# Recurrence stage of a transformer layer: another order of du and delta, and constants loaded in the stage before

## The diff under test

mixer_in loads mixer_scan's constants and stores B and C to memory before it ends; the identity is loaded once for all three stages. At the start of mixer_scan VectorE makes the first two deltas, the first two du and two of the first eight diagonals, and ScalarE makes the other six during the first tile; GpSimd made all of these. TensorE turns du (step 4) and makes the next delta (step 5, was 6) ahead of the sums of that step. ScalarE copies du out in step 5 (was 6), and does Abs, Relu and Exp of the coming delta in step 7, so that only Ln stands alone in step 1. finish and close, which add the skip and apply the gate, pass their value through y_ps instead of u. The buffer of the B rows, now also mixer_in's for raw weights, takes w_out piece by piece during the last tile, and experts starts from it.

```diff
-        wi_raw = st.sb("wi_raw", [P, 2, KC, BANK])
+        wi_raw = rows[:].rearrange("p (s k) n -> p s k n", s=2)
...
-                    for dst, src in ((bi, b_in), (wc, w_conv), (bc, b_conv), (wx, w_x)):
+                    for dst, src in ((bi, b_in), (wc, w_conv), (bc, b_conv), (wx, w_x)) + to_load[1]:
...
+            sp.wait_ge(xd_out, G)
+            sp.dma_start(bc_scratch, xd[DTR:XD, :]).then_inc(a_in, 16)
+            sp.wait_ge(a_in, 64)
...
-        abs_no = lambda t: 2 * t + 1 if t < 2 else 4 * t + 1
-        relu_no = lambda t: 2 * t + 2 if t < 2 else 4 * t + 2
-        exp_no = lambda t: 5 + t if t < 2 else 4 * t + 3
-        log_no = lambda t: 7 + t if t < 2 else 4 * t + 4
+        abs_no = lambda t: 2 * t + 1 if t < 2 else 4 * t - 1
+        relu_no = lambda t: 4 * t
+        exp_no = lambda t: 2 * t + 2 if t < 2 else 4 * t + 1
+        log_no = lambda t: 5 + t if t < 2 else 4 * t + 2
+
+        finish_no = lambda t: 2 * t + 1
+        close_no = lambda t: 2 * t + 2
+        EARLY = 2
+
+        diag_no = lambda k: BG * (k + 1 - EARLY)
...
         @block.sync
         def _(sp):
-            sp.dma_start(bc_scratch, xd[DTR:XD, :]).then_inc(bc_out, 16)
-            for dst, src in ((wd[0:DTR, :], w_dt), (a_neg[:], a_log), (dsk[:], d_skip), (ident[:], ident_dram)):
-                sp.dma_start(dst, src).then_inc(w_in, 16)
-            sp.wait_ge(bc_out, 16)
             for g in range(G):
                 cols = slice(g * BANK, (g + 1) * BANK)
                 for n in range(N):
@@ -931,6 +932,10 @@
                           .then_inc(row_in[n // 4], 16)
                     sp.dma_start(c_row[:, n, :], bc_scratch[N + n, cols].partition_broadcast(P))\
                       .then_inc(row_in[n // 4], 16)
+            for k in range(PAIRS):
+                sp.wait_ge(even_driven, PAIRS * (TILES - 1) + k + 1)
+                sp.dma_start(rows[:, k, :], w_out[:, k, :]).then_inc(w_out_in, 16)
+            sp.wait_ge(w_out_in, 16 * PAIRS)
...
-            pool.wait_ge(w_in, 64)
-            pool.wait_ge(b_turned_out, 1)
-            for k in range(PAIRS):
-                nc.gpsimd.tensor_tensor(diag[:, k], ident[:].unsqueeze(1).to_broadcast([P, BG, L]),
-                                        b_turned[:, 0:BG, 2 * k + 1].unsqueeze(2).to_broadcast([P, BG, L]),
-                                        ALU.mult).then_inc(diag_out, 1)
-            add_delta(0)
-            make_du(0)
             for t, k, q in steps[:2]:
                 drive_even(t, k, q)
             for t, k, q in steps:
                 weigh_odd(t, k, q)
-                if k == 2 and t + 1 < TILES:
+                if k == 2 and 1 <= t < TILES - 1:
                     add_delta(t + 1)
-                if k == 3 and t + 1 < TILES:
+                if k == 3 and 1 <= t < TILES - 1:
                     make_du(t + 1)
                 if q + 2 < len(steps):
                     drive_even(*steps[q + 2])
...
-            def empty_delta(t):
+            def size_delta(t):
                 act.wait_ge(d_made, t + 1)
                 if t >= 3:
                     act.wait_ge(du_out, t - 2)
                 nc.scalar.activation(delta[:, t % 3], y_ps[:, (t + 1) % 2 if t >= 2 else t, :], ACT.Abs).then_inc(soft_out, 1)
-                if t >= 2:
+
+            def relu_delta(t):
+                if t >= 4:
                     act.wait_ge(delta_out, t - 1)
-                nc.scalar.activation(relu[:, t % 2], y_ps[:, (t + 1) % 2 if t >= 2 else t, :], ACT.Relu).then_inc(soft_out, 1)
+                nc.scalar.activation(relu[:, t % 2], y_ps[:, (t + 1) % 2, :], ACT.Relu).then_inc(soft_out, 1)
...
-            def make_diagonal(k):
-
-                act.wait_ge(odd_driven, PAIRS * (DT - 1) + k + 1)
+            def make_diagonal(k, g):
+
+                if g:
+                    act.wait_ge(odd_driven, PAIRS * (DT - 1) + k + 1)
                 for b in range(BG):
                     nc.scalar.activation(diag[:, k, b], ident[:], ACT.Copy,
-                                         scale=b_turned[:, BG + b, 2 * k + 1:2 * k + 2]).then_inc(diag_out, 1)
-
-            for step in (empty_delta, exp_delta, log_delta):
-                for t in range(2):
-                    step(t)
+                                         scale=b_turned[:, BG * g + b, 2 * k + 1:2 * k + 2]).then_inc(diag_out, 1)
+
+            for t in range(2):
+                size_delta(t)
+                exp_delta(t)
+            for t in range(2):
+                log_delta(t)
             act.wait_ge(a_ready, 2)
             act.wait_ge(zeroed, 3)
...
+                if t == 0 and k + EARLY < PAIRS:
+                    make_diagonal(k + EARLY, 0)
                 if k == 1 and 1 <= t < TILES - 1:
-                    exp_delta(t + 1)
                     log_delta(t + 1)
-                if k == 6 and t + 1 < TILES:
+                if k == 5 and t + 1 < TILES:
                     empty_du(t + 1)
                 if k == 7 and t + 2 < TILES:
-                    empty_delta(t + 2)
+                    size_delta(t + 2)
+                    relu_delta(t + 2)
+                    exp_delta(t + 2)
                 if 2 <= q - PAIRS * (DT - 1) < 2 + PAIRS:
-                    make_diagonal(q - PAIRS * (DT - 1) - 2)
+                    make_diagonal(q - PAIRS * (DT - 1) - 2, 1)
...
+            def first_delta(t):
+                dve.wait_ge(soft_out, log_no(t))
+                dve.scalar_tensor_tensor(out=delta[:, t], in0=y_ps[:, t, :], scalar=0.0, in1=delta[:, t], op0=ALU.max,
+                                         op1=ALU.add).then_inc(delta_out, 1)
+
+            def first_du(t):
+                dve.wait_ge(delta_out, t + 1)
+                dve.tensor_tensor(du[:, t], delta[:, t], u[:, t, cols_of(t)], ALU.mult).then_inc(du_out, 1)
+
+            def first_diagonal(k):
+                dve.tensor_tensor(diag[:, k], ident[:].unsqueeze(1).to_broadcast([P, BG, L]),
+                                  b_turned[:, 0:BG, 2 * k + 1].unsqueeze(2).to_broadcast([P, BG, L]),
+                                  ALU.mult).then_inc(early_diag, 1)
+
+            dve.wait_ge(b_turned_out, 1)
+            first_diagonal(0)
+            first_delta(0)
+            first_du(0)
+            first_diagonal(1)
+            first_delta(1)
+            first_du(1)
...
-                dve.scalar_tensor_tensor(out=u[:, d, cols_of(t)], in0=u[:, d, cols_of(t)], scalar=dsk[:, d:d + 1],
+                dve.scalar_tensor_tensor(out=y_ps[:, t % 2, :], in0=u[:, d, cols_of(t)], scalar=dsk[:, d:d + 1],
                                          in1=y_ps[:, t % 2, :], op0=ALU.mult, op1=ALU.add).then_inc(skipped, 1)
 
             def close(t):
                 d = t % DT
-                dve.wait_ge(skipped, t + 1)
-                dve.tensor_tensor(u[:, d, cols_of(t)], u[:, d, cols_of(t)], gate[:, d, cols_of(t)], ALU.mult)
+                dve.wait_ge(skipped, finish_no(t))
+                dve.tensor_tensor(u[:, d, cols_of(t)], y_ps[:, t % 2, :], gate[:, d, cols_of(t)], ALU.mult)\
+                   .then_inc(skipped, 1)
...
-                    pe.wait_ge(skipped, t - 1)
+                    pe.wait_ge(skipped, close_no(t - 2))
                 else:
-                    pe.wait_ge(soft_out, relu_no(t))
+                    pe.wait_ge(delta_out, t + 1)
...
-                pe.wait_ge(diag_out, k + 1 if t < DT else PAIRS + BG * (k + 1))
+                if t < DT and k < EARLY:
+                    pe.wait_ge(early_diag, k + 1)
+                else:
+                    pe.wait_ge(diag_out, diag_no(k) if t < DT else diag_no(PAIRS - 1) + BG * (k + 1))
...
-                    pe.wait_ge(soft_out, relu_no(min(t + 1, TILES - 1)))
+                    if t:
+                        pe.wait_ge(soft_out, exp_no(min(t + 1, TILES - 1)))
...
+                if k == 4 and t + 1 < TILES:
+                    turn_du(t + 1)
+                if k == 5 and t + 2 < TILES:
+                    pe.wait_ge(du_t_out, t + 2)
+                    make_delta(t + 2, (t + 1) % 2)
                 add_even(t, k, q)
                 if q >= 1:
                     add_odd(*steps[q - 1])
-                if k == 4 and t + 1 < TILES:
-                    turn_du(t + 1)
-                if k == 6 and t + 2 < TILES:
-                    pe.wait_ge(du_t_out, t + 2)
-                    make_delta(t + 2, (t + 1) % 2)
             add_odd(*steps[-1])
...
-            wo, pw = (Stage(nc, early, "e").sb(name, shape) for name, shape in (("w_out", [P, DT, D]),
-                                                                               ("pw", [P, KC, D])))
+            pw = Stage(nc, early, "e").sb("pw", [P, KC, D])
+        wo = rows
...
-            sp.dma_start(wo[:], w["w_out"]).then_inc(first_in, 16)
-            sp.dma_start(ident[:], ident_dram).then_inc(first_in, 16)
...
-            pe.wait_ge(first_in, 32)
...
+        ident = st.sb("ident", [P, P])
+        rows = st.sb("rows", [P, DT, D])
```

(70 more changed lines are left out.)

## What the kernel has to compute

```python
xc, res = jnp.split(x @ w_in + b_in, 2, axis=-1)          # 1024 channels each
u = jax.nn.silu(_causal_conv(xc, w_conv, b_conv))
A = -jnp.exp(A_log)                                        # 1024 x 16
dt, B, C = jnp.split(u @ w_x, [DTR, DTR + N], axis=-1)     # 64, 16, 16
delta = jax.nn.softplus(dt @ w_dt)
deltaA = jnp.exp(delta[..., None] * A)
deltaBu = delta[..., None] * B[:, :, None, :] * u[..., None]
# over positions: h = deltaA * h + deltaBu
y = jnp.einsum('bldn,bln->bld', hs, C) + u * D
return y * jax.nn.silu(res) @ w_out
```

## Where the time went without the edit

| | before |
|---|---|
| time, median of 3 runs (lowest to highest) | 2245.58 us (2243.32 to 2246.79) |
| profiled execution: its time; its span | 2248.75 us; 2247.0 us |
| busy in the span: PE, DVE, ACT, POOL | 2012.0, 1450.3, 851.2, 1196.6 us |
| 1740 to 1800 us (inside mixer_scan): PE, DVE, ACT, POOL | 52.44, 54.27, 35.80, 49.56 us of 60 |

### Profiler output for the unedited kernel

The page is one execution under the profiler, slowest core; times in us unless marked ns, Lnnn a source line. Parts: engine busy times, 40 slices in busy tenths (PEclk is TensorE's granted clock), DMA queues, the critical chain, the costliest instruction groups (busy, mean ns, idle before and its releaser), DMA issues. The chain is left out here.

```text
span 2247.0 us, 41708 instructions
## 1 busy us (share of the span) xinstructions
PE 2012.0 (90%) x15544; PEld 1429.2 (64%) x15544; DVE 1450.3 (65%) x1436; ACT 851.2 (38%) x1217; POOL 1196.6 (53%) x849
## 2 busy tenths in 40 slices
PE   6989999999999999999755699688888887899999
PEld 3867777777777777777543377355545553478874
DVE  5137666766766766666655471499989994736654
ACT  1124444444444444444322132455565551123320
POOL 3136666666666666666544400688878882312100
PEclk9999999999999999999855899799999998989999
DMA  4545555555555555554320400500030003001201
GB/s 171 155 138 172 168 168 167 168 168 166 169 170 167 166 163 174 167 171 140 119 69 30 166 19 1 122 1 1 8 106 1 1 0 122 35 0 52 66 4 38
DMA packets 180883, 229.71 MB, mean 102 GB/s; under 512 B 21232, under 2 KB 112112, under 8 KB 174416
## 3 DMA queue, kind: packets, MB, share of 16 engines
q1 hardware_dynamic: 180688, 227.04, 32.7%
HBM read 153.43 MB, written 73.53 MB: 101 GB/s over the span
## 5 line engine op out<-in xcount | busy, mean ns | idle before, releaser
L368 POOL TENSOR_TENSOR a_half<-a_pt 128x1024 f32<-128x1024 f32 x128 | 306.8, 2397 | 375.8 <-ACT a_pt L418 375.8
L418 ACT ACTIVATE a_pt<-a_shift 128x2048 f32<-128x2048 f32 x128 | 245.1, 1915 | 557.3 <-PE a_o L600 461.9
L487 DVE TENSOR_TENSOR a_shift<-a_s,a_neg_rows 128x2048 f32<-128x2048 f32 x128 | 293.3, 2292 | 195.9 <-ACT a_neg_rows L430 195.9
L474 DVE TENSOR_REDUCE a_top<-a_s 128x128 f32<-128x2048 f32 x128 | 293.1, 2290 | 74.8 <-PE a_s L575 74.8
L575 PE MATMUL a_s<-a_q_stack,a_stack 32*128 32x128 f32 x4096 | 163.9, 301 | 49.1 <-DVE a_shift L487 40.2
L966 POOL TENSOR_TENSOR s_odd_seen<-s_odd_state,s_c_row 128x512 f32<-128x512 f32 x128 | 162.5, 1269 | 79.7 <-DVE s_odd_state L1075 73.3
L534 PE MATMUL a_pj<-p_c_hi,p_wk_hi 128*128 128x512 f32 x448 | 198.5, 443 | 0.0
L575 PEld LDWEIGHTS a_s<-a_q_stack,a_stack 32*128 32x128 f32 x4096 | 138.6, 202 | 94.1 <-DVE a_shift L487 72.7
L1143 PE MATMUL s_ps<-s_even_seen,s_ident 128*128 128x512 f32 x256 | 140.4, 630 | 59.6 <-DVE s_even_seen L1084 59.5
L359 POOL TENSOR_TENSOR p_c_lo<-a_raw,p_c_hi 128x512 fp32r<-128x512 f32 x120 | 152.9, 1274 | 73.9 <-ACT p_c_hi L405 73.9
L1067 DVE TENSOR_TENSOR_SCAN s_ps<-s_ps,s_even_drive 128x512 f32<-128x512 f32 x128 | 156.4, 1222 | 54.0 <-ACT s_ps L1033 39.6
(11 more groups left out here) (204 smaller groups left out, 3858.8 us busy)
## 6 DMA issues: line engine op xcount, KB each, us to landing
kv_scratch<-a_k_new SPq DMA_DIRECT2D x128, 256.0 KB, 2.5
kv_scratch<-a_v_new SPq DMA_DIRECT2D x128, 256.0 KB, 3.7
a_stack<-kv_scratch SPq DMA_DIRECT2D x512, 64.0 KB, 2.3
a_v<-kv_scratch SPq DMA_DIRECT2D x32, 1024.0 KB, 6.2
a_raw<-in_ctx SPq DMA_DIRECT2D x120, 256.0 KB, 3.4
a_q_stack<-q_scratch SPq DMA_DIRECT2D x128, 64.0 KB, 2.2
s_c_row<-bc_scratch SPq DMA_DIRECT2D x32, 256.0 KB, 5.2
e_ew_raw<-in_ew SPq DMA_DIRECT2D x8, 1024.0 KB, 4.8
```

The costliest lines, as they stand in the source:

```text
L368: nc.gpsimd.tensor_tensor(half[:], w[:, 0:2], w[:, 2:4], ALU.add).then_inc(halved, 1)
L418: nc.scalar.activation(pt_head(g, p), shift[:].rearrange("p (i n) -> p i n", n=BANK), ACT.Exp).then_inc(exped, 1)
L474: dve.tensor_reduce(top[:], s_ps[:].rearrange("p i n -> p (i n)").rearrange("p (k q) -> p q k", q=L), AX.X, ALU.max).then_inc(blocked, 1)
L487: dve.tensor_tensor(shift[:].rearrange("p (k q) -> p k q", q=L), s_ps[:].rearrange("p i n -> p (i n)").rearrange("p (k q) -> p k q", q=L), ...
```

## Forecast, written ahead of the run

The prediction took VectorE to set the pace in the recurrence, interrupted only by waits for ScalarE's even decays. Its terms, 34 + 12 + 13 + 8.5 = 67.5 us, all on the path, gave 2178 us, with a range of 2164 to 2198.

## On the chip

Run time went down by 3.4%.

The changed kernel takes 2169.66 us (median of 4 runs, 2168.14 to 2171.66) against 2246.18 us for the kernel before beside it: a ratio of 0.9664, with a 95% interval from 0.9649 to 0.9679. That is 76.5 us less; 2178 us (2164 to 2198) was predicted.

The account below looks back on a forecast made before the run.

Parts of the forecast that it names:

- the four terms: Gains of 34 us in ScalarE waits, 12 in the gate's product, 13 at the start, 8.5 at the end: 67.5 us.
- The waits for ScalarE: In the recurrence, VectorE's 39.6 us of waits for even decays lose 34 us, with du and delta ahead of the sums.
- A reason beside it: In the recurrence, ScalarE's burst when it comes for the delta is shorter by Exp; no separate size given within the 34 us.
- some waits stay where ScalarE also makes diagonals: Around the eighth and ninth tiles, the rest of the 39.6 us of waits stays after 34 us go.
- The gate's product: On VectorE's path, reading y from PSUM cuts it from 1.47 to about 0.7 us: 15 x 0.77, 12 us.
- The start: In mixer_scan, without the constants' wait and GpSimd's diagonals, delta and du on VectorE, the first scan comes 13 us earlier.
- The end: After the last gate, 8.5 of the 8.97 us before the product by w_out go, with weights and identity there.
- The doubt that GpSimd or TensorE would hold VectorE back: Once VectorE is faster, GpSimd and TensorE have little slack, which could hold back some 15 us.
- The rival: TensorE, waiting for du before its sums, stalls scans 7 us a tile in 15 tiles: near 2252 us; slower had chance 0.03.

## Afterwards

### Why the prediction was right

The time was inside the range, 8.3 us under the predicted 2178 us, and each of the four terms came out near its size; the main mechanism was right, with one reason beside it that was not.

**The waits for ScalarE, predicted at 34 us gone, are the main cause.** VectorE's idle time for even decays fell from 39.6 to 2.4 us, so 37.2 us went, half of the 76.5 us. The cause is the place of du and delta on TensorE: with both put back behind the sums, and the delta and ScalarE's copy of du one step later again, the kernel took 2207.72 us, 38.1 us more, and the wait was 38.8 us. ScalarE had stood for 4.46 us at the end of a tile until the raw delta came, and had lost its lead over the scans; as changed it stands there for 1.01 us. The earlier steps alone are not enough: with them, but still behind the sums, the kernel took 2183.55 us, with 15.0 us of waits. The place ahead of the sums in the old steps was not run. Nor does every stop of ScalarE cost VectorE time: for the turned du it stands 3.73 us a tile as changed, longer than the 2.84 us before, and VectorE still waits only once in the whole recurrence. With the earlier steps behind the sums that stop was 6.26 us, and waits came back.

**A reason beside it was wrong.** The prediction also gave credit to a shorter burst on ScalarE, in which Ln stands alone. With Exp put back beside Ln the kernel took 2168.29 us, the same as changed, with the same 2.4 us of wait. With the old order and Exp put back the waits were 38.9 us, against 38.8 us with the old order alone: Exp's place only decides whether there are 27 short waits or 15 long ones. The longer burst costs nothing as long as ScalarE is ahead. That some waits stay where ScalarE also makes diagonals was right, but they are 2.4 us, one wait about the start of the ninth tile, not 5.6.

**The gate's product, predicted at 12 us.** It fell from 1471 to 679 ns on 16 tiles, 12.7 us. With the value going through SBUF again it took 1536 ns, GpSimd's du took 1726 instead of 1271 ns, the recurrence took 12.3 us more and the kernel 2185.18 us. VectorE and GpSimd stood in each other's way: by their ends, an instruction of GpSimd that was under way ended first, then the product, then du. The Trainium skill's page "SBUF — State Buffer" (sections "SBUF: two separate sides" and "Who interferes with whom") says that a VectorE instruction with two inputs in SBUF contends with a GpSimd instruction that reads SBUF, and that the one that starts first holds the shared port pair for its whole length while the other blocks; with at most one input in SBUF, and outside VectorE's 2-port modes, there is no contention. The traces agree in both directions: 1536 ns with u and the gate read from SBUF, 679 ns with y read from PSUM, beside the same work on GpSimd. With GpSimd idle, at the end of the kernel before, the product took 0.69 us with both inputs in SBUF.

**The start, predicted at 13 us.** From the start of the stage to the first scan it took 23.32 us before and 10.81 us after, 12.5 us less. By the two traces, ScalarE began the first delta 1.51 us after the stage's start instead of 7.17 us, its Ln came 3.70 us behind that instead of 5.14 us, and the first scan 5.60 us behind the start of Ln instead of 11.01 us. So about 5.7 us come ahead of the delta, where ScalarE had stood for the constants, 1.4 us in it, and 5.4 us behind it, where GpSimd's work had been. No run puts these parts back, so the division is read and not shown.

**The end, predicted at 8.5 us.** The product by w_out starts 0.32 us after the last gate instead of 9.00 us (read as 8.97 in the prediction). With w_out alone loaded late again it started 8.55 us after the gate and the kernel took 2178.79 us, 9.1 us more: w_out's load alone makes that wait, although the trace of before had put it down to the identity, which came last of the two.

**The rest.** From the first scan to the last gate the traces differ by 50.1 us, of which the waits and the gate's product are 49.9. In the traces the four terms sum to 71.1 us, against 67.5 predicted. The measured 76.5 us hold 2.8 us more that the prediction lacked, TensorE's clock at the product by w_out, told below; for the remaining 2.6 us no cause is shown, and the stretches outside the recurrence vary by as much between profiles of the same code. So nothing shows why the time came out that much lower, and that part is chance as far as is known. The three parts put back one by one cost 38.1, 15.5 and 9.1 us, and the start gave 12.5 us in the traces: 75.2 of 76.5 us, so they hardly overlap.

The doubt that GpSimd or TensorE would hold VectorE back, for some 15 us, did not come true: VectorE is busy for 59.82 of 60 us in a late stretch of the recurrence, with TensorE at 57.25 and GpSimd at 54.32 us. The rival, a stall of the scans because TensorE waits for du ahead of the sums, was not seen either: over the recurrence VectorE is idle for 6.1 us ahead of its even scans and not at all ahead of the weighing. The rival's 2252 us also do not follow from its own terms: 2245.58 us, less the 33.5 us of the other three gains, plus 105 and less 39.6 us, are about 2277 us.

### What to carry to other kernels

Where an engine that works in order sets the pace through a short lead, look for the operands that it stands for, and when in its round. Here, making them earlier and ahead of work that nobody was waiting for took 37.2 of 39.6 us of waits away, while shortening the engine's own burst by 0.6 us a tile gave nothing. A product of two SBUF operands on VectorE beside a busy GpSimd, where VectorE sets the pace, is worth passing through PSUM: here 0.8 us each time. Weights that a stage needs first can take over a buffer whose last reader has just gone through it, which was worth 9.1 us here.

### What the runs showed of the hardware

TensorE's clock at the product by w_out was not counted in the prediction. In the first microseconds of that product the granted clock was 0.56 before, 1.00 after, and 0.65 in the kernel that loads w_out late:

```profile
1882.60:1889.00 6.40, 6.34 (x9) 0.56 1.00 397
```

```profile
1808.40:1815.00 6.60, 6.60 (x16) 1.00 0.80 267
```

```profile
1815.00:1822.00 7.00, 6.08 (x10) 0.65 1.02 411
```

(The stretch, its length, PE busy and matmuls, granted clock, DMA share, GB/s.) TensorE had been idle for 10.5, 1.8 and 10.1 us ahead of it. At 1.00 the clock is at its upper level of 2.4 GHz, and near 0.5 mostly at the lower one of 1.2 GHz: in about as long a stretch 9 matmuls started at 0.56 and 16 at 1.00. The product took 2.8 us less after than before, and 2.0 us of that were lost again with the late load. So the load ahead of this stage cost 8.2 us of waiting and then 2.0 us more at the lower clock. The Trainium skill's page "TensorE: Matmul & The Clock Gate" (section "What's actually happening") says that the array's clock is halved when the engine has been idle and full when it is busy; these rows agree, with 0.56 and 0.65 after some 10 us of idle time and 1.00 after 1.8 us.

Behind that product the clock can differ between profiles of the same code. The last stretch, from the product to the end, took 357.24 us in the kernel with du and delta behind the sums again, and 361.47 us in the one that has Exp put back as well, although the kernels do not differ there. The same 64 small matmuls took 10.82 us in the first and 13.21 us in the second, at granted clocks of 0.66 and 0.53:

```profile
1945.42 10.82 PE L1532 MATMUL e_ps<-e_rw,e_x1T 128*128 128x8 f32 x64 [1.50 <-DVE e_x1T L1414]
```

```profile
1945.96 13.21 PE L1532 MATMUL e_ps<-e_rw,e_x1T 128*128 128x8 f32 x64 [1.50 <-DVE e_x1T L1414]
```

```profile
1945.40:1956.20 10.80, 10.78 (x65) 0.66 0.00 0
```

```profile
1945.90:1959.10 13.20, 13.14 (x65) 0.53 0.01 1
```

That is 2.4 of the 4.2 us. A difference of up to 4 us in this stretch between two profiles therefore says nothing about a change.
